# Cross attention with experts on one core: order of the first loads, a longer first filler, and raw angles ahead of the centring

**Trace summary.** The page is one execution under the profiler, slowest core; times in us unless marked ns, Lnnn a source line. Parts: engine busy times, 40 slices in busy tenths (PEclk is TensorE's granted clock), DMA queues, the critical chain, the costliest instruction groups (busy, mean ns, idle before and its releaser), DMA issues.

```text
span 324.8 us, 6599 instructions
## 1 busy us (share of the span) xinstructions
PE 309.5 (95%) x1902; PEld 261.7 (81%) x1902; DVE 283.3 (87%) x624; ACT 242.0 (75%) x877; POOL 224.9 (69%) x349
## 2 busy tenths in 40 slices
PE   6997999999999999999999999999999999889884
PEld 4474778888888888889888888889888888778772
DVE  4699998999989998999889988999889978978873
ACT  2698898868887777677787777677788777667731
POOL 5699979888879789488776779478776776334200
PEclk9999999999999999999999999999999999999997
DMA  7902321201000100001000100001000000001000
GB/s 231 337 4 67 99 81 65 68 16 34 1 2 17 49 2 1 0 19 50 0 1 18 49 0 0 0 16 48 0 0 0 33 2 0 1 2 33 2 0 32
DMA packets 7081, 11.23 MB, mean 35 GB/s; under 512 B 912, under 2 KB 5392, under 8 KB 7056
## 3 DMA queue, kind: packets, MB, share of 16 engines
q1 hardware_dynamic: 6480, 9.62, 9.0%
q0 software_dynamic: 288, 1.05, 0.9%
q10 hardware_dynamic: 288, 0.26, 0.2%
HBM read 9.88 MB, written 1.05 MB: 34 GB/s over the span
## 4 chain that ended last, share of the span: by engine, by line
PE 73%; DVE 11%; ACT 6%; issue 4%; POOL 3%; DMA 3%; SPq 0%; DVEq 0%; ACTq 0%; POOLq 0%
PE ps_tr L1157 7%; PE ps_pT L1157 6%; PE ps_o L1152 5%; PE ps_s L1152 4%; PE ps_s L1154 4%; PE ps_s L1153 4%; PE ps_o L1154 4%; PE ps_o L1153 4%; PE ps_q L1152 4%; PE ps_q L1154 4%; PE ps_q L1153 4%; PE ps_kv L1153 3%; PE ps_kv L1154 3%; PE ps_pT L1153 3%; PE ps_pT L1152 3%
## 5 line engine op out<-in xcount | busy, mean ns | idle before, releaser
L676 ACT ACTIVATE probs<-ps_s,sbias,qscale 128x256 f32<-128x256 f32 x124 | 68.7, 562 | 37.6 <-DVE sbias L905 37.0
L767 DVE TENSOR_TENSOR pT_lo<-ps_pT,pT_hi 128x512 fp32r<-128x512 f32 x64 | 43.6, 683 | 6.1 <-ACT pT_hi L549 6.1
L263 POOL TENSOR_TENSOR qrot<-qprod 128x256 f32<-128x256 f32 x30 | 22.1, 738 | 33.9 <-DVE qprod L801 33.6
L549 ACT ACTIVATE pT_hi<-ps_pT 128x512 fp32r<-128x512 f32 x64 | 38.0, 598 | 7.2 <-PE ps_pT L1157 7.2
L1157 PE MATMUL ps_pT<-ident,probs 128*128 128x128 f32 x256 | 38.4, 274 | 2.9 <-DVE probs L934 2.3
L470 POOL TENSOR_TENSOR probs<-probs,rsums_pool 128x512 f32<-128x512 f32 x31 | 32.9, 1060 | 10.7 <-DVE rsums_pool L1109 10.7
L801 DVE TENSOR_TENSOR qprod<-ps_q,q_tab 128x1024 f32<-128x1024 f32 x32 | 39.1, 1221 | 1.3 <-PE ps_q L1154 0.5
L898 DVE TENSOR_REDUCE ps_o<-ps_s 128x2 f32<-128x512 f32 x60 | 38.7, 688 | 0.5 <-PE ps_s L1154 0.5
L1152 PE MATMUL ps_s<-kT_lo,qT_hi 128*128 128x256 f32 x128 | 38.7, 302 | 0.3 <-DVE qT_lo L767 0.2
L1157 PEld LDWEIGHTS ps_pT<-ident,probs 128*128 128x128 f32 x256 | 30.5, 140 | 10.1 <-DVE probs L934 3.0
L1154 PE MATMUL ps_s<-kT_hi,qT_hi 128*128 128x256 f32 x128 | 36.0, 281 | 0.0
(11 more groups left out here) (232 smaller groups left out, 981.0 us busy)
## 6 DMA issues: line engine op xcount, KB each, us to landing
w_raw<-in_weights SPq DMA_DIRECT2D x9, 512.0 KB, 3.6
x_ln<-in_x SPq DMA_DIRECT2D x8, 128.0 KB, 2.3
w_hi<-in_weights POOLq DMA_DIRECT2D x2, 512.0 KB, 6.8
x_res<-in_x SPq DMA_DIRECT2D x8, 128.0 KB, 2.0
out<-later_tokens SPq DMA_DIRECT2D x8, 128.0 KB, 1.9
ctx_raw<-in_ctxT SPq DMA_DIRECT2D x6, 128.0 KB, 2.0
w_raw<-in_weights SPq DMA_DIRECT2D x2, 256.0 KB, 4.9
ffn_in_w<-in_experts_in SPq DMA_DIRECT2D x1, 136.0 KB, 5.8
```

The source lines that it names most:

```text
L549: return a_.activation(dst, src, ACT.Copy)
L676: ins = a_.activation(probs[:, h, :], ps_s[h // 2][:, (h % 2) * KEYS:(h % 2 + 1) * KEYS], ACT.Exp, bias=sbias[:, h:h + 1], scale=qscale[:, ...
L767: return v_.tensor_tensor(dst, src, hi.bitcast(F32), ALU.subtract)
```

**Starting point.**

| what | value |
|---|---|
| time, median of 3 runs | 325.67 us (325.27 to 325.71) |
| profiled execution, its own time | 326.51 us |
| its span | 324.8 us |
| PE busy | 309.5 us, 95% |
| DVE busy | 283.3 us, 87% |
| ACT busy | 242.0 us, 75% |
| POOL busy | 224.9 us, 69% |

**Reference program.**

```python
def attention(draft, context, Wq, Wk, Wv, Wo, q_norm_w, k_norm_w, ctx_pos, draft_pos):
    q = rms_norm((draft @ Wq.T).reshape(B, 128, 16, 128), q_norm_w)
    kv_in = concatenate([context, draft], axis=1)          # 256 keys
    k = rms_norm((kv_in @ Wk.T).reshape(B, 256, 4, 128), k_norm_w)
    v = (kv_in @ Wv.T).reshape(B, 256, 4, 128)
    q, k = rope(q, draft_pos), rope(k, concatenate([ctx_pos, draft_pos], axis=1))
    probs = softmax(q @ k.T / sqrt(128))                   # 4 query heads share one key head
    return (probs @ v).reshape(B, 128, 2048) @ Wo.T

def ffn(x, router_w, down_w, up_w):
    weights = softmax(x @ router_w.T)                      # 8 experts, top 2 kept
    return sum_e(silu(x @ down_w[e].T) @ up_w[e] * weights[e] * in_top2[e])

x = x + attention(layernorm(x), context, ...)
x = x + ffn(layernorm(x), ...)
```

**Change tried.** Four edits, all in the start phase. The load of the key weight's second half (256 KB) moves from SyncE's queue, where it was fourth, to ScalarE's, second there. ScalarE's queue now issues the first context tile, that half, and the norm weights last; before it issued the norm weights first. TensorE's first filler waits for three constants (the identity is the third) and not four, and has 20 transposes and not 16. VectorE multiplies out the raw angles of the later tiles before it centres the first x tile, not after.

```diff
@@ sync
             sp.dma_start(raw(wK)[:, 0:GRP], w_d[wK][:, 0:GRP]).then_inc(s_wk_half, 16)
-            sp.dma_start(raw(wK)[:, GRP:CH], w_d[wK][:, GRP:CH]).then_inc(s_w[wK], 16)
             for c in (wQ, wV):
                 load_w(sp, c)
@@ scalar
+            load_ctx(act, slice(0, P))
+            act.dma_start(raw(wK)[:, GRP:CH], w_d[wK][:, GRP:CH]).then_inc(s_w[wK], 16)
             act.dma_start(norm_w[:, :, :, :].rearrange("p a h f -> p (a h f)"), norm_d).then_inc(s_norm, 16)
-            load_ctx(act, slice(0, P))
             act.wait_ge(s_const, 4)
@@ vector
             clamp(first_trig)
+            angles(v_, later_trig).then_inc(s_raw_ang, 1)
             ln1_apply(0)
-            angles(v_, later_trig).then_inc(s_raw_ang, 1)
             dve.wait_ge(s_ktab, KV // 2)
@@ tensor
-            pe.wait_ge(s_const, 4)
-            keep_busy(16, ps_tr)
+            pe.wait_ge(s_const, 3)
+            keep_busy(20, ps_tr)
             pe.wait_ge(s_ctx, 16)
```

**Effect.** New time over old: 1.0143, so slower.

The kernel after took 329.92 us (median of 4 runs, 328.34 to 330.91), the kernel before 325.47 us beside it; the ratio is 1.0143, 95% interval 1.0114 to 1.0171. It is 4.5 us slower, where 0.9 us faster was forecast.

The account below looks back on a forecast made before the run. The prediction took the first 11 us, a chain from the key weight's first half through TensorE to kprod, as the bound. kprod at about 9.8 instead of 10.69 gains 0.85 us, passed to the end: 324.8 us, range 323.6 to 326.0.

Parts of the forecast that it names:

- What happens before the first scores moves the whole span: From kprod to first scores at 22.11 us, engine gaps are at most a few tenths; an earlier kprod moves the whole span.
- The norm weights are in use at about 5.8 us, so the x transposes still fit behind the first matmuls: Start phase: norm weights, queued behind 384 KB, used at about 5.8 us, not 3.34; xn near 8.2, flips from 8.50 to 8.71.
- GpSimd then needs about 2 us to the root, and xn follows: After the norm weights, POOL's three operations (1.1 us) and ln1's two (0.9 us) put rstd near 7.8, xn near 8.2.
- The rotary tables are ready before TensorE's part ends: Before kprod: the tables allow it from about 9.3 us, ahead of its forecast start at about 9.8.
- The key weight's first half lands as before, at 6.53 us: Start of the chain of waits: the DMA of the key weight's first half, landing at 6.53 us in the kernel before.
- The longer filler gives the first weight matmuls full speed, and half of the 1.7 us from it is gained: TensorE's start: 20 flips until about 6.3 us; 3.92 us of work shrinks to about 2.2, half of that likelier.
- The strongest way to worse, the norm weights landing at 7.5 us and costing 0.5 us: Start phase: xn at 9.9 us, second-half matmuls near 11.1, kprod 0.5 us later, time 326.2 us; slower had chance 0.14.
- The raw angles ahead of the centring cost nothing: VectorE's start phase: the raw angles (1.08 us) fill its wait and cost nothing.

**Why the prediction was wrong.**

The main cause of the loss is the place of the norm weights' load. Behind the context and the key weight's second half on ScalarE's queue, the weights came into use at 8.33 us instead of 3.34. GpSimd handles them before the layer norm's reciprocal root, so the normed x came at 11.00 us and not 6.40, and TensorE stood still for 2.61 us. With that load put first again and all else of the change kept, the kernel took 325.58 us against 324.83 for the kernel before (ratio 1.0056), where the full change has 1.0143. With only the loads moved and reordered as in the change, old filler and old order of the angles, it took 329.48 us (1.0163). With the late load kept and only the root moved ahead of the wait for it, it took 326.46 us (1.0060).

- *What happens before the first scores moves the whole span: held.* In the eight traced kernels the first scores start between 20.07 and 26.82 us, and the span less that start is 302.0 to 302.9 us in each. The loss of 4.0 us in span is a loss of 4.7 us at the start. (One gap on the way from kprod to the first scores is 0.55 us, more than the few tenths that were read.)
- *The norm weights are in use at about 5.8 us, so the x transposes still fit behind the first matmuls: this is the step that failed.* They were in use at 8.33, landing 6.4 us after their issue at 1.73 (2.4 us after it in the kernel before), and kprod started at 13.58 us where 9.8 was forecast. Only the 384 KB ahead of them on their own queue were counted. But the loads issued by SyncE run at the same time: from 1.80 to 8.45 us about 2 MB were moved (273, 285, 354 and 395 GB/s over 2.2, 2.0, 1.35 and 1.1 us), while the loads issued ahead of or with the norm weights, on both queues, come to less than 1 MB. The rest is later loads of SyncE's queue that moved beside them. The Trainium skill, "DMA: Bandwidth & Descriptors", section "Queues, rings and completion order", says that SyncE's and ScalarE's queues are rings on the same 16 engines, which take turns between them; the trace agrees, with over 1 MB of the later loads moved by the time the norm weights are in use.
- *GpSimd then needs about 2 us to the root, and xn follows: right in kind, somewhat short.* From 8.33 to xn's end it took 2.67 us; the forecast had 2.4.
- *The rotary tables are ready before TensorE's part ends: held.* The last key table ended at 12.13 us, and kprod waited for TensorE until 13.58.
- *The key weight's first half lands as before, at 6.53 us: missed.* It was taken as unchanged in the sum. With the second half on the other queue, the first half landed at 7.2 us, and the second half, needed later, at 4.9. With the half moved alone, the norm weights still first, the first half landed at 7.61 us and the ratio was 1.0036 (1.0005 to 1.0067). So the move has a cost of its own, which can make up part or all of the 0.56% that is left when only the norm weights are put back; that it is the later landing which costs was not shown.
- *The longer filler gives the first weight matmuls full speed, and half of the 1.7 us from it is gained: full speed was seen in the trace, but not shown to be the filler's doing, and no gain was measured.* They took 1.10 us and not 2.05. Yet with the old filler of 16 they took 1.10 us in one traced kernel and 2.04 in another, and with the filler of 20 they took 2.04 us when only GpSimd's order was changed. With the old loads, the new filler and the angles first, the time was 324.93 us against 325.27 (ratio 0.9996, 0.9979 to 1.0013). The profile of before was of one execution at 326.51 us, 0.8 us above the median of 325.67, with slow first matmuls; a gain read from it need not be there in others. Whether the median execution of before has fast first matmuls was not traced, so that stays open.
- *The strongest way to worse, the norm weights landing at 7.5 us and costing 0.5 us: the right mechanism, mis-sized.* What was left out is what an idle TensorE brings. From xn to the end of the second half the forecast took 1.2 us, which is full speed (1.10 us for transposes and second half with the norm weights put first again); in the full change it took 2.40 us. In the gap the granted clock fell from 1.00 to 0.50 and came back near 16 us, so that transposes and second half took 0.53 us more than in the trace of before, where a part of them was slow too, and the second kprod came another 0.88 us later. The shifted work then met GpSimd's: two additions of VectorE took 1.24 and 1.26 us instead of 0.42. These follow-ons, with the 0.94 us lost from there to the first scores, are half of the 4.7 us. With 20 filler transposes in the gap, the clock stayed at 1.00, the additions took 0.42 us, the first scores came at 23.52 us and the kernel took 327.92 us (ratio 1.0124, 1.0086 to 1.0162); over all runs the share of the clock is thus likely but not settled, since the interval overlaps that of the full change.
- *The raw angles ahead of the centring cost nothing: held.* xn still waited 3.13 us for the root behind them. With the old loads they put xn at 7.00 us and not 6.40, but TensorE came to it only at 7.28.

Open: why the kernels with the half on ScalarE's queue and the norm weights first scatter (324.69 to 327.96 and 323.63 to 329.80 us) while each of their traces shows a good start. Their longer executions were not traced. The angles were not tried without the longer filler.

**What to carry to other kernels.**

Before a small load is put behind large ones, follow who waits for it in program order: here three tiny operations on 128 KB held a whole engine, and with it a result that does not use those weights. Time a load's landing by all bytes in flight on all queues, not by those ahead of it on its own: here 128 KB, issued last on one queue, landed at 8.1 us, and 256 KB issued at the same time on the other at 7.2. Count a new gap on TensorE at more than its length: in the one trace of the full change 2.3 us at the x transposes grew to 4.7 us at the first scores, by the slower clock and the meeting of other engines' work.

**What the runs showed that was not expected.**

- The granted clock of the profile can read 1.00 while TensorE runs at half speed. With only the loads moved and reordered it reads 1.00 from 11 to 14 us, and the two 512-column passes from 11.39 us on take 1.92 us, as the same pair does in the full change at a granted clock of 0.50, against 1.02 at full speed. The Trainium skill, "TensorE: Matmul & The Clock Gate", section "Seeing it yourself", warns that clock events in traces have been seen to be unreliable; these durations agree.
- A start with the same filler was traced at either speed. Filler of 16: first pair of matmuls 1.10 us with only the key weight's second half moved, 2.04 us with all the load edits. Filler of 20: 1.10 us in the full change, 2.04 us with GpSimd's root put ahead of its wait for the norm weights.
- VectorE's addition of two SBUF tiles took 1.24 us beside a GpSimd operation of 1.04 us on SBUF tiles, and 0.42 us alone. In the other seven traces the same additions never met it, and the way from the second kprod to the first scores took 9.30 or 9.31 us. It also goes the other way: with the angles in their old place GpSimd's first table product took 1.08 us beside VectorE's multiplication of the angles, and 0.59 us where the angles came earlier (old loads, filler of 20). So the earlier angles shorten the tables' way, which counts only where kprod waits for the tables. In order, the first two lines from the kernel before, the last from the other:

```profile
6.32 1.08 DVE L257 TENSOR_TENSOR probs<-pos_f,pos_freq 128x896 f32<-128x896 f32 x1
...
6.64 1.08 POOL L421 TENSOR_TENSOR k_tab<-norm_w,cos_t 128x128 f32<-128x128 f32 x1 [0.76 <-ACT cos_t L602]
...
6.72 0.59 POOL L421 TENSOR_TENSOR k_tab<-norm_w,cos_t 128x128 f32<-128x128 f32 x1 [0.76 <-ACT cos_t L602]
```
